# Self-attention of a two-layer decoder: the turn moved behind the weighing, and the row maxima moved to another PSUM bank

## The diff under test

The turn of pair p-1 goes from behind the fifth score to behind the weighing. The turned row maxima go from the third maxima bank into the bank of the turned output, so the maxima products rotate through the three banks without a break, and each waits only for the reduction three products earlier. VectorE normalises pair p-2 in step p, the reciprocal behind the fourth reduction and the normalisation behind the fifth. Outside the steps, the first row maxima are turned earlier, and the rings that turn the context (layer 0) and the output weights (layer 1) in the last two steps get three banks where they had two.

```diff
--- before.py
+++ after.py
@@ -351,20 +351,16 @@
         n, q = j // QT, j % QT
         if j == 0:
             pe.wait_ge(self.loaded[s], 96 // self.R * (p - s) + 96)
-        if j < 3:
-            reached(pe, self.mrow_ready, 2 * (p - 1) if j == 2 else 0)
-            reached(pe, self.max_read, 8 * p - (1, 0, 2)[j])
-        else:
-            pe.wait_ge(self.max_read, 8 * p + j - 2)
-        pe.matmul(self.max_bank[j % 3][:], self.qs[s][0:self.STK, n, q * P:(q + 1) * P],
+        reached(pe, self.max_read, 8 * p + j - 2)
+        pe.matmul(self.max_bank[(2 * s + j) % 3][:], self.qs[s][0:self.STK, n, q * P:(q + 1) * P],
                   self.ks[s][0:self.STK, n % self.KN, :], start=True, stop=True).then_inc(self.maxed, 1)
 
     def max_rows(self, pe, p, s):
 
         pe.wait_ge(self.ms_ready, p + 1)
-        pe.wait_ge(self.max_read, 8 * (self.NP if self.late(p, 2) else p + 2) - 2)
+        reached(pe, self.o_read, p - 2)
         for q in range(QT):
-            last = pe.matmul(self.max_bank[2][0:HD + 2, q * P:(q + 1) * P],
+            last = pe.matmul(self.t_bank[0:HD + 2, q * P:(q + 1) * P],
                              self.ms[s % 2][:, q, :, :].rearrange("p n w -> p (n w)")[:, 0:HD + 2],
                              self.st.ident_r[:], start=True, stop=True)
         last.then_inc(self.mrow_turned, 1)
@@ -395,7 +391,9 @@
     def turn(self, pe, p):
 
         pe.wait_ge(self.oT_ready, p + 1)
-        reached(pe, self.o_read, p)
+        pe.wait_ge(self.mrow_ready, 2 * self.NP if self.late(p, 2) else 2 * (p + 3))
+        if self.late(p, 2):
+            pe.wait_ge(self.o_read, p)
         for q in range(QT):
             last = pe.transpose(self.t_bank[:, q * P:(q + 1) * P], self.oT[:, q * P:(q + 1) * P], self.st.ident[:])
         last.then_inc(self.turned, 1)
@@ -416,12 +414,12 @@
             for k in range(8):
                 m(k)
                 self.score(pe, p, s, k)
-                if k == 4 and not self.early(p, 1):
-                    self.turn(pe, p - 1)
             if next_rows:
                 self.max_rows(pe, p + 1, (s + 1) % R)
             for kt in range(QT):
                 self.weigh(pe, p, s, kt)
+            if not self.early(p, 1):
+                self.turn(pe, p - 1)
 
         self.rounds(pe, step)
         self.turn(pe, self.NP - 1)
@@ -467,7 +465,7 @@
     def rows(self, act, p, s):
         act.wait_ge(self.mrow_turned, p + 1)
         for n in range(2):
-            act.activation(self.qs[s][self.STK:self.STK + 2, n, :], self.max_bank[2][HD * n:HD * n + 2, :], ACT.Copy)\
+            act.activation(self.qs[s][self.STK:self.STK + 2, n, :], self.t_bank[HD * n:HD * n + 2, :], ACT.Copy)\
                 .then_inc(self.mrow_ready, 1)
 
     def take_oT(self, act, p):
@@ -498,7 +496,7 @@
         if j == 0:
             reached(dve, self.ms_ready, p)
         dve.wait_ge(self.maxed, 8 * p + j + 1)
-        dve.tensor_reduce(self.mx[:, j // QT, j % QT:j % QT + 1], self.max_bank[j % 3][:], AX.X, ALU.max)\
+        dve.tensor_reduce(self.mx[:, j // QT, j % QT:j % QT + 1], self.max_bank[(2 * s + j) % 3][:], AX.X, ALU.max)\
             .then_inc(self.max_read, 1)
 
     def split_max(self, dve, p, s):
@@ -536,26 +534,28 @@
     def vector(self, dve, beside=None, ahead=None):
 
         def step(p, s):
-            reducing, done = not self.late(p, 2), not self.early(p, 1)
+            reducing, done = not self.late(p, 2), not self.early(p, 2)
+            for j in range(8):
+                if reducing:
+                    self.reduce(dve, p + 2, (s + 2) % self.R, j)
+                if done and j == 3:
+                    self.invert(dve, p - 2)
+                if done and j == 4:
+                    self.normalise(dve, p - 2)
             if reducing:
-                for j in range(8):
-                    self.reduce(dve, p + 2, (s + 2) % self.R, j)
+                self.split_max(dve, p + 2, s)
             elif beside:
                 beside(p - self.NP + 2)
-            if done:
-                self.invert(dve, p - 1)
-            if reducing:
-                self.split_max(dve, p + 2, s)
-            if done:
-                self.normalise(dve, p - 1)
-                self.add_out(dve, p - 1)
+            if not self.early(p, 2):
+                self.add_out(dve, p - 2)
             if ahead and isinstance(p, int):
                 ahead(p)
 
         self.rounds(dve, step)
-        self.invert(dve, self.NP - 1)
-        self.normalise(dve, self.NP - 1)
-        self.add_out(dve, self.NP - 1)
+        for p in range(self.NP - 2, self.NP):
+            self.invert(dve, p)
+            self.normalise(dve, p)
+            self.add_out(dve, p)
 
 
 def persistent(st):
@@ -835,7 +835,7 @@
             for c in range(CC):
                 fa_jobs.append(([fa_ctx[:, b * QT + q, c * P:(c + 1) * P] for q in range(QT)],
                                 *(x[:, c, b * S:(b + 1) * S] for x in fa_ctxT)))
-        fa_ring = Ring(st, "fac", att.max_bank[0:2], fa_jobs)
+        fa_ring = Ring(st, "fac", att.max_bank, fa_jobs)
 
         def job_of(t):
             return 2 * t + 2 if t < KC else t + KC + 1
@@ -986,10 +986,10 @@
                 pe.wait_ge(att.ks_made, 1)
                 pe.wait_ge(ident_r_made, 1)
                 pe.wait_ge(v_read, B)
+                att.max_rows(pe, 0, 0)
                 maxima(1, range(1, 4))
                 project(B - 1, 4)
                 maxima(1, range(4, 8))
-                att.max_rows(pe, 0, 0)
                 pe.wait_ge(lo_done, B * KC)
 
                 def turn_context(n):
@@ -1029,9 +1029,10 @@
                         for t in AFTER[f]:
                             ring.take_hi(act, job_of((b + 1) * QT + t))
                 act.activation(att.warm[:], st.ident[:, 0:1], ACT.Exp)
-                for f in range(NF):
+                for f in range(NF - 1):
                     take(B - 1, f)
                 att.rows(act, 0, 0)
+                take(B - 1, NF - 1)
 
                 def scale_first_weights(p):
                     first = att.NP - 11
@@ -1601,7 +1602,7 @@
                 jobs.append(([self.raw[f // KC][:, f % KC, c * P:(c + 1) * P] for c in range(KC)],
                              *(x[:, :, at * P:(at + 1) * P] for x in w)))
         self.ring = Ring(st, "l1r", self.att.max_bank[0:2], jobs)
-        self.out_ring = Ring(st, "l1o", self.att.max_bank[0:2],
+        self.out_ring = Ring(st, "l1o", self.att.max_bank,
                              [([self.ow_raw[:, f, c * P:(c + 1) * P] for f in range(KC)],
                                *(x[:, c, :] for x in self.ow)) for c in range(KC)])
         self.bank = self.att.score_bank
@@ -1705,7 +1706,8 @@
                 if b == B - 1:
                     for p, j in self.maxima_after(n):
                         att.maximum(pe, p, p, j)
-        att.max_rows(pe, 0, 0)
+                    if n == self.NT - 2:
+                        att.max_rows(pe, 0, 0)
         pe.wait_ge(att.ks_made, 1)
 
         def turn_out_weights(n):
```

## What the kernel has to compute

```python
# layer 0: one K and V of width 32 for all heads
Q = (x @ Wq_w.T + Wq_b).reshape(b, l, 16, 32)
K = x @ Wk_w.T + Wk_b
V = x @ Wv_w.T + Wv_b
attn = softmax(einsum('bqhd,bkd->bhqk', Q, K) * scale, axis=-1)
out = einsum('bhqk,bkd->bqhd', attn, V)
...
# layer 1: per-head K and V, and an output projection
attn = softmax(einsum('bthd,bshd->bhts', q, k) * scale, axis=-1)
ctx = einsum('bhts,bshd->bthd', attn, v)
out = ctx @ out_w.T + out_b
```

## Baseline

| | |
|---|---|
| median of 3 runs | 2588.95 us (2587.87 to 2589.41) |
| profiled execution, time | 2589.41 us |
| profiled execution, span | 2587.7 us |
| TensorE (PE) busy | 2415.8 us, 93% |
| VectorE (DVE) busy | 1743.3 us, 67% |
| ScalarE (ACT) busy | 1183.2 us, 46% |
| layer 0, 110 to 346 us: TensorE / VectorE / ScalarE busy | 236.0 / 187.7 / 172.9 of 236 us, granted clock 1.00 |
| layer 0 reductions of maxima (L501) | 256, 681 ns each |
| layer 1 reductions of maxima (L501) | 256, 680 ns each |

### One profiled run, no edit

How to read it: one execution, slowest core, us unless ns; L and a number is a source line. 1 busy time by engine, 2 the same in 40 slices (tenths; PEclk the granted TensorE clock), 3 DMA queues, 4 the chain that set the end, 5 groups by cost and what they waited for, 6 DMA issues and landing times. The chain is left out here.

```text
span 2587.7 us, 38285 instructions
## 1 busy us (share of the span) xinstructions
PE 2415.8 (93%) x11324; PEld 1773.7 (69%) x11324; DVE 1743.3 (67%) x3696; ACT 1183.2 (46%) x2318; POOL 157.6 (6%) x263
## 2 busy tenths in 40 slices
PE   7899988799999899999996999999999999999679
PEld 5555556677777677555564777777777777776457
DVE  6577877778887744666656666766766676676643
ACT  3477755323333522677722444444444444444221
POOL 0000000100000000000031010101010100000100
PEclk9999999899999999999998999999999999999789
DMA  5622200000000225443201000000000000000101
GB/s 163 195 74 71 67 1 1 1 1 0 0 0 1 86 98 179 118 98 96 51 0 57 9 13 12 14 6 16 4 16 4 16 9 11 12 0 0 43 0 65
DMA packets 71226, 104.10 MB, mean 40 GB/s; under 512 B 14090, under 2 KB 27146, under 8 KB 71018
## 3 DMA queue, kind: packets, MB, share of 16 engines
q1 hardware_dynamic: 71146, 103.08, 13.5%
HBM read 73.16 MB, written 29.88 MB: 40 GB/s over the span
## 5 line engine op out<-in xcount | busy, mean ns | idle before, releaser
L3145 DVE SCALAR_TENSOR_TENSOR x_res<-xa_out_bank,xa_den,x_res 128x512 f32 (+1 forms) x256 | 191.4, 748 | 158.2 <-PE xa_out_bank L2785 158.2
L3054 ACT ACTIVATE xa_pT_hi<-xa_t_bank 128x512 fp32r<-128x512 f32 x256 | 149.6, 597 | 125.9 <-PE xa_t_bank L2922 125.9
L501 DVE TENSOR_REDUCE l1s_mx<-l1s_max_bank 128x1 f32<-128x512 f32 x256 | 156.4, 680 | 69.0 <-PE l1s_max_bank L359 68.9
L3065 ACT ACTIVATE xa_prob<-xa_prob,xa_nmax 128x512 f32<-128x512 f32 x256 | 182.7, 716 | 30.0 <-DVE xa_nmax L3127 30.0
L2785 PE MATMUL xa_out_bank<-xa_o_w,xa_o_hi 128*128 128x512 f32 x512 | 173.9, 421 | 22.3 <-DVE x_res L3145 20.8
L3109 DVE TENSOR_TENSOR xa_pT_lo<-xa_t_bank,xa_pT_hi 128x512 fp32r<-128x512 f32 x256 | 175.7, 687 | 23.1 <-ACT xa_pT_hi L3054 19.0
L501 DVE TENSOR_REDUCE l0s_mx<-l0s_max_bank 128x1 f32<-128x512 f32 x256 | 156.8, 681 | 47.0 <-PE l0s_max_bank L359 46.9
L3127 DVE CUSTOM_DVE_ANT_0 xa_prob<-xa_s_bank,xa_mask_bias 128x512 f32<-128x512 f32 x256 | 171.1, 687 | 20.2 <-PE xa_s_bank L2785 9.6
L2171 DVE SCALAR_TENSOR_TENSOR ffn_yT<-ffn_y,ffn_ysc,ffn_yT 128x512 f32<-128x512 f32 x176 | 129.3, 745 | 46.8 <-PE ffn_y L1919 46.7
L2922 PE MATMUL xa_t_bank<-ident,xa_prob 128*128 128x128 f32 x1024 | 150.7, 275 | 0.0
L2922 PEld LDWEIGHTS xa_t_bank<-ident,xa_prob 128*128 128x128 f32 x1024 | 121.0, 141 | 39.7 <-issue 18.3
(11 more groups left out here) (477 smaller groups left out, 5860.9 us busy)
## 6 DMA issues: line engine op xcount, KB each, us to landing
l0s_q<-l_q SPq DMA_DIRECT2D x96, 128.0 KB, 2.4
l1s_q<-l_q SPq DMA_DIRECT2D x96, 128.0 KB, 3.1
l1s_k<-l_k SPq DMA_DIRECT2D x96, 128.0 KB, 3.2
l0s_k<-l_k SPq DMA_DIRECT2D x96, 64.0 KB, 2.4
x_res<-in_x_dram SPq DMA_DIRECT2D x4, 1024.0 KB, 9.6
l_q<-l_q_hi SPq DMA_DIRECT2D x16, 256.0 KB, 2.6
l_q<-l_q_lo SPq DMA_DIRECT2D x16, 256.0 KB, 3.2
l_q<-l_hi SPq DMA_DIRECT2D x16, 256.0 KB, 2.1
```

What stands on the lines that cost most here:

```text
L501: dve.tensor_reduce(self.mx[:, j // QT, j % QT:j % QT + 1], self.max_bank[j % 3][:], AX.X, ALU.max)\
L3054: act.activation(pT_hi[:, kt % (QT - 1), :], t_bank[kt % 2][:], ACT.Copy).then_inc(pT_hi_done, 1)
L3065: act.activation(prob[:, q, :], prob[:, q, :], ACT.Exp, bias=nmax[:, q:q + 1], scale=-1.0, accum_out=den[:, r, 0, q:q + 1]).then_inc(exp_d ...
L3145: dve.scalar_tensor_tensor(xt, out_bank[:], den[:, r, 2, q:q + 1], xt, ALU.mult, ALU.add)\
```

## Measured

Slower: a run takes 0.74% more time than it did.

| | before | after |
|---|---|---|
| median, runs taken beside each other | 2588.41 us (4 runs) | 2605.16 us (4 runs) |
| ratio | | 1.0074, 95% interval 1.0059 to 1.0088 |
| span of the profiled execution | 2587.7 us | 2606.5 us |
| PE / DVE / ACT busy | 2415.8 / 1743.3 / 1183.2 us | 2435.3 / 1742.4 / 1182.4 us |

What follows compares the result with a forecast made beforehand. TensorE was taken as the bound in both self-attention stages. About +0.4 us a step over 60 steps, less 4 us at the ends: 2589 + 24 - 4 = 2609 us; predicted 2608 us, range 2594 to 2618.

Steps and rivals of the forecast that it cites:

- the first part would not get shorter without the turn: Steady step: VectorE's reductions, 0.61 us each, hold the last maxima product near 3.9 us instead of 3.84.
- the turn would come on top behind the weighing: Steady step: the four moved transposes add their own 0.25 to 0.36 us, since nothing hides them there.
- The two terms together: Steady steps of both self-attention stages: about +0.4 us a step, times 60, +24 us.
- the first term: Steady step, from the first maxima product to the row maxima: 0.0 to 0.2 us longer.
- the second: Steady step, behind the weighing: the turn's own 0.25 to 0.36 us, added.
- The other parts of the change: Ends of both stages: earlier starts and third context-tile bank give back 4 us; dropped row-maxima waits bring nothing in steady steps.
- The way to the other side: Steady step: one change between product kinds saved, 0.2 us; if VectorE keeps up, 2577 us; chance of faster 0.10.

## Review

### Why the prediction was right

A step works one pair of heads. In its first part TensorE computes eight maxima products of a later pair (VectorE reduces each, from one of three PSUM banks) between eight score products, and then turns the row maxima; in its second part it weighs the values. The forecast was slower, 2608 us between 2594 and 2618; measured were 2605.16 us beside 2588.41, a ratio of 1.0074 (1.0059 to 1.0088).

**The main cause.** The change took four transposes of TensorE's (the turn of the previous pair's output) out of the part of the step where TensorE computes maxima products faster than VectorE can reduce them, and put them behind the weighing of the values, where nothing hides them. In the part that they left TensorE now waits for the reductions instead: 4.30 us from the first maxima product to the row maxima, against 4.29 with the turn inside. So the step in the loop grew by the turn alone, 0.41 us, from 8.22 to 8.63 (the unrolled ones by 0.35). Over the 56 steady steps of both layers that is 22.1 us.

This was shown from four sides. Moving the turn alone, with only its normalisation a pair later, made the kernel 0.92% slower, the steps 8.60 us. Putting it back in the changed kernel, its normalisation behind the fifth reduction, took 12 of the 17 to 19 us away, and nearly all of it where no new wait came up (layer 0: 8.25 us a step in the loop). Leaving three of its four transposes out of the kernel before gave nothing (ratio 0.9998, 0.9988 to 1.0007): waits on the reductions stood in their place. And with VectorE's reductions cut to half of the columns, so that TensorE no longer waits for them in the steady steps, the kernel before and the changed one took 2575.6 and 2571.2 us, steps of 8.22 and 8.16: the loss is there only while VectorE sets the pace of the maxima products.

**The steps of the argument.**

- That the first part would not get shorter without the turn was worked out from VectorE's eight reductions, 4.87 us, 0.61 each, and the three banks: the last maxima product needs the fifth reduction done. Right. (4.87 / 8 counts the full length of the last one; from start to start it is 0.60 us, 0.01 less, which changes nothing here.) It was put at 0.0 to 0.2 us longer; measured 0.01 to 0.02 in the steady steps of the loop and 0.03 to 0.04 less in the unrolled ones. The last maxima product was put at 3.9 us behind the first and started at 3.73 (1111.65 to 1115.38): the reciprocal in front of the fifth reduction delayed it by 0.11 us (1114.57 to 1114.68), not by the 0.20 that its row shows as its length. From there to the row maxima it was 0.57 us, where the 4.4 left 0.5, since the last product's weights are held.
- By the Trainium skill, "VectorE: DVE Perf Modes", the section on the errata, a VectorE operation that reads 512 fp32 values from PSUM takes (120 + 512) cycles of 0.96 GHz, an estimate of 0.66 us. The rows lie on both sides of it: 0.68 us is the length of one reduction, 0.60 us the distance between the starts of two. The distance is what decides here.
- That the turn would come on top behind the weighing was right; it was put at 0.25 to 0.36 us and costs 0.41. The two terms together were put at 0.4 us a step, and the measured mean is 0.39 (22.1 us in 56 steps), so the sum held in part by luck: the first term was a little high, the second low, and it was taken over 60 steps.
- The other parts of the change (earlier start, third bank in the rings, no wait of the row maxima on VectorE) were put at 4 us in all. The times can't settle that: the kernel with the turn moved alone was at 1.0092 and the whole change at 1.0074, 4.7 us apart with intervals that overlap. In the traces these parts are worth 2.5 us up to the last weighing of layer 1. 2.2 of them are the last two steps of layer 0, 18.48 us with three banks and 20.71 with two, where VectorE's evictions of the turned context had held TensorE; the 21.31 of the kernel before hold a stretch of lower clock as well. The earlier start of layer 0 gives 0.3 to 0.6 us (first weighing at 103.78, against 104.39 with the turn moved alone and 104.08 with one transpose of four). In layer 1, which was put at about as much as layer 0, no gain is seen: from the last weighing of layer 0 to the first of layer 1 it is 682.1 us with the turn moved alone and 682.4 in the kernel after. The dropped wait of the row maxima brought nothing to the steady loop, as forecast. What was left out: both stages end 0.7 us later. Two turns now stand behind the last weighing, and the second one waits for ScalarE's copy of its input, which starts only when the first is done, and for VectorE's normalisation from the first (in layer 0 both end at 378.58 us).
- The way to the other side was a saving in changes between kinds of products, priced at 0.2 us a step. There is a saving, but of a third of that: with the reductions halved, the turn behind the weighing gives steps shorter by 0.06 us. With full reductions it disappears in the wait.

**How a maxima product waits.** Undisturbed, maxima and score products start 0.235 us apart. One whose bank VectorE frees late has its weight load held as well (in the kernel after both start at 1114.11), and then the next score starts 0.34 us behind it (1114.45). The Trainium skill, "TensorE: Matmul & The Clock Gate", in the section on what happens step by step when a matmul is issued, says that weight loads can be pulled ahead of matmuls in flight. The traces agree: weights that are loaded ahead (in the kernel before at 1104.28 for a product at 1104.51) go with 0.235 us, weights that wait together with their product with 0.34.

### What to carry to other kernels

An engine's work beside another engine's slower pace may be free: before such a filler is moved, work out the pace of the other engine in the part that it leaves (here the fifth of eight reductions at 0.60 us each, against maxima products offered every 0.47 us) and ask what hides it in the place where it goes. TensorE showed as busy without a gap in the steady steps of the kernel before, and yet three of its four transposes in each step could be taken out for nothing; that a bound engine has no idle rows does not say that its work is all on the path. A fast way to find out is to cut the filler, or the work of the engine that is suspected of setting the pace, to a part and time both.

### What was not expected of the hardware

- The address of a result costs VectorE time in a loop. With the turn put back in the changed kernel, the normalisation stood 0.43 us behind its reciprocal in the loop of layer 1 and 0.03 us in its unrolled steps, and that kernel kept steps of 8.65 us in that loop, against 8.33 unrolled. In the gap the trace has register instructions of the normalisation's line on VectorE's sequencer, 0.26 and 0.05 us: in layer 1 the normalisation writes to a place that depends on the pair, in layer 0 to a fixed buffer, and there the gap is 0.03 us in all but two steps. The kernel before has the same instructions in layer 1's loop and a gap of 0.16 to 0.24 us in front of the normalisation, 5.4 us in 24 steps, put down to "issue", at a place where it costs nothing. That a fixed buffer would close the gap in layer 1 was not tried.
- The first maxima product behind the turn or the weighing is 0.48 to 0.50 us long, and its score starts 0.32 to 0.34 us later in place of 0.235. That may be the price of a change from one kind of product to the other, but its weights start together with it there too (in the kernel before at 1103.93 and 1103.94, and 1106.72 and 1106.75), as with a product that is held; no run separates the two.
- The first step of layer 0 runs at the lower clock, in the kernel before (0.50 from 100 to 104 us) and after alike, and not in the profiled execution of the kernel after with half reductions. In the kernel after TensorE idles 1.46 us for VectorE in front of the last maxima products of the second pair, and 0.18 us more behind the first of them; with half reductions it is 1.19 us, and no further wait follows. Stretches of 4 us of the kernel after and then of the one with half reductions (busy us of each engine, granted clock, DMA share, GB/s):

```profile
96.00:100.00 4.00, 3.82 (x9) 2.85 (x10) 3.90 (x9) 1.70 (x3) 0.00 (x0) 0.56 0.43 131
100.00:104.00 4.00, 4.00 (x15) 2.93 (x16) 3.35 (x5) 2.84 (x6) 0.00 (x0) 0.58 1.12 239
```

```profile
92.00:96.00 4.00, 3.98 (x16) 2.98 (x17) 3.76 (x12) 2.81 (x6) 0.00 (x0) 1.00 0.43 131
96.00:100.00 4.00, 4.00 (x23) 1.49 (x21) 1.06 (x4) 2.41 (x5) 0.00 (x0) 1.00 1.07 216
```

A granted clock near 0.5 is the 1.2 GHz level. From the first score of layer 0 to its weighing the kernel after takes 6.65 us, with half reductions 3.94, which is 2.7 us less; a steady step's first part is 0.47 us shorter by the halving alone, so some 2.2 us are left for the clock (an estimate). The other 4.4 of the 7.1 us by which the first weighing came earlier lie ahead of the first score. The kernel before with half reductions still fell to 0.54 in that place, behind 1.19 and 0.88 us of idle time, and took 6.83 us there.
